# Start of a fused LoRA, attention and two-layer mixture kernel: own semaphores for tables and labels, permuted biases by transfer, another order of the projections

**Profiler page.** One profiled execution on the slowest core, in us unless ns is written; L12 is line 12 of the kernel. 1 busy time (PEld: TensorE's weight loads), 2 busy tenths in 40 slices (PEclk: granted clock), 3 DMA queues, 4 the chain that ended last, 5 costly groups with the idle time before them and its releaser, 6 DMA issues.

```text
span 717.1 us, 15395 instructions
## 1 busy us (share of the span) xinstructions
PE 663.1 (92%) x5594; PEld 495.0 (69%) x5594; DVE 384.1 (54%) x752; ACT 335.7 (47%) x531; POOL 128.4 (18%) x166
## 2 busy tenths in 40 slices
PE   5587979999999999999999999999999999999794
PEld 3245758667687668867687667876687676978683
DVE  4747760667446564557456574466545574343325
ACT  2453427354636364353735356262744546354342
POOL 1111101015001060014200150012500161005000
PEclk9969989999999999999999999999999999999897
DMA  7005305003051131503033040602124030513100
GB/s 252 0 31 193 102 34 203 16 1 134 15 194 58 37 109 56 193 0 117 29 124 125 4 143 10 212 26 80 66 86 162 0 117 16 172 66 132 56 5 16
DMA packets 19835, 60.84 MB, mean 85 GB/s; under 512 B 3220, under 2 KB 3416, under 8 KB 19800
## 3 DMA queue, kind: packets, MB, share of 16 engines
q1 hardware_dynamic: 19080, 60.05, 24.1%
q10 hardware_dynamic: 720, 0.32, 0.2%
HBM read 58.26 MB, written 2.10 MB: 84 GB/s over the span
## 4 chain that ended last, share of the span: by engine, by line
PE 85%; DVE 9%; issue 2%; ACT 2%; DMA 1%; ACTq 0%; POOL 0%; DVEq 0%
PE banks L541 13%; PE banks L691 12%; PE banks L546 11%; PE banks L713 11%; PE banks L542 11%; PE banks L649 8%; PE banks L627 5%; PE banks L609 5%; DVE m_nat L1022 3%; PE banks L732 2%; DVE q_heads L1015 2%; PE banks L632 1%; PE banks L590 1%; PE banks L657 1%; PE banks L596 1%
## 5 line engine op out<-in xcount | busy, mean ns | idle before, releaser
L1056 DVE SCALAR_TENSOR_TENSOR h_lo<-banks,h_hi 128x512 fp32r<-128x512 f32 x160 | 110.4, 690 | 145.7 <-ACT h_hi L848 144.7
L848 ACT ACTIVATE h_hi<-banks 128x512 fp32r<-128x512 f32 x160 | 95.5, 597 | 121.5 <-PE banks L546 118.5
L691 PEld LDWEIGHTS banks<-x,ring 128*128 128x128 f32 x768 | 95.9, 197 | 23.4 <-issue 9.6
L691 PE MATMUL banks<-x,ring 128*128 128x128 f32 x768 | 107.0, 286 | 4.1 <-DVE x L1102 2.8
L713 PE MATMUL banks<-h_ex,ring 128*128 128x128 f32 x768 | 103.5, 278 | 0.0
L713 PEld LDWEIGHTS banks<-h_ex,ring 128*128 128x128 f32 x768 | 94.5, 192 | 4.4 <-issue 2.4
L1022 DVE TENSOR_REDUCE m_nat<-banks 128x8 f32<-128x1024 f32 x64 | 76.5, 1217 | 14.7 <-PE banks L609 14.5
L845 ACT ACTIVATE h_ex<-banks,wab_g 128x512 f32<-128x512 f32 x64 | 44.0, 688 | 85.7 <-PE banks L691 84.8
L809 ACT ACTIVATE probs<-banks 128x1024 f32<-128x1024 f32 x64 | 63.8, 1024 | 36.4 <-PE banks L632 36.3
L541 PE MATMUL banks<-h_hi,sh_hi 128*128 128x512 f32 x160 | 71.7, 448 | 1.0
L541 PE MATMUL banks<-x_hi,sh_hi 128*128 128x512 f32 x160 | 72.3, 452 | 0.0
(11 more groups left out here) (141 smaller groups left out, 905.3 us busy)
## 6 DMA issues: line engine op xcount, KB each, us to landing
ring<-experts SPq DMA_DIRECT2D x96, 512.0 KB, 3.9
ring<-shared SPq DMA_DIRECT2D x5, 512.0 KB, 6.6
x<-xT SPq DMA_DIRECT2D x8, 256.0 KB, 2.6
s<-sT SPq DMA_DIRECT2D x8, 256.0 KB, 4.2
out<-x SPq DMA_DIRECT2D x8, 256.0 KB, 2.1
const<-consts ACTq DMA_DIRECT2D x1, 257.5 KB, 3.8
wraw<-wqkvo SPq DMA_DIRECT2D x1, 256.0 KB
gw_sb<-gw SPq DMA_DIRECT2D x1, 256.0 KB, 3.6
```

The lines of the kernel that those rows point to most:

```text
L691: last = nc.tensor.matmul(bank[:, cc * P:cc * P + P], ring[:, n % RING, cc * P:cc * P + P], src, start=True, stop=True)
L848: nc.scalar.activation(dst, bank_h[u % 2], ACT.Relu).then_inc(act_unit, 1)
L1056: nc.vector.scalar_tensor_tensor(h_lo[:, u % 2], bank_h[u % 2], 0.0, h_hi[:, u % 2].bitcast(F32), ALU.max, ALU.subtract).then_inc(dve_lo, 1)
```

**Timings so far.**

| what | us |
|---|---|
| time, median of 3 | 718.99 (717.95 to 719.49) |
| the profiled execution: its time | 718.97 |
| its span in the trace | 717.1 |
| TensorE busy | 663.1 (92% of the span) |
| VectorE busy | 384.1 (54%) |
| ScalarE busy | 335.7 (47%) |
| GpSimd busy | 128.4 (18%) |

**Reference program.**

```python
def reference(x, lang, side, length, label, ...):
    # 1: low-rank update and embedding, chosen by language
    t = einsum('bsd,brd->bsr', x, lora_A[lang])
    x = x + einsum('bsr,bdr->bsd', t, lora_B[lang]) + lang_embed[lang][:, None, :]
    # 2: attention; 16 heads of 8; query from side, keys from x and from the own position of side
    q  = (side + b_self) @ Wq + bq
    kp = (x + b_prev) @ Wk + bk            # masked: key index < length
    ks = (side + b_self) @ Wk + bk         # one own score per query
    score = concat([q @ kp.T, (q * ks).sum(-1)]) / sqrt(8)
    w = softmax(score)
    x = x + (w[..., :-1] @ (x @ Wv + bv) + w[..., -1:] * (side @ Wv + bv)) @ Wo + bo
    # 3: one labelled expert and two shared networks (128-512-128, relu), gated by a softmax
    # 4: two labelled experts and three shared networks, gated by a softmax
```

**Patch.**

- The tables that the first step waits for are now the language numbers and three columns of the constants. The rest of the constants, the lengths, the bias vectors and four small transfers go on a semaphore of their own, and the labels on another. All of them are issued by ScalarE's queue, five more than before.
- The query and key biases come permuted from memory into `own`, by four transfers of 32 partitions, instead of by a product with a permuted identity (`perm`).
- `proj` now runs q, own keys, own values on TensorE (before: own keys, own values, q), and ScalarE evicts them in that order. This is in the handlers that all groups share.
- The first scores of the first group come ahead of the `self` step, and its even scores sit in the upper banks.
- `pad` (the mask by length) is a step of its own, which in the first group comes behind the biases; there the low half of s comes behind it, and the mask columns for the maxima (`tables`) come behind the second maximum. In the other groups `pad` stands directly behind `lora1`, where its instructions were.

```diff
-START = [a("load"), a("consts"), a("load_s"), a("lora1"), a("stage"), a("natural"), a("split_s"),
-         a("lora2"), a("split_x"), a("biases"), a("proj"), a("self"), p("load"),
-         a("S", 0), a("S", 1), a("M", 0), a("M", 1), a("S", 2), a("M", 2), a("M", 3), a("S", 3), a("M", 4), a("M", 5),
-         *[a("high_w", e) for e in range(5)], a("M", 6), a("M", 7), a("mexp"), *heads(a, "q_heads"), a("mt"), *heads(a, "m_heads"), a("self_sub"), a("self_w"),
+START = [a("load"), a("consts"), a("load_s"), a("lora1"), a("stage"), a("natural"), a("high_s"), a("lora2"),
+         a("split_x"), a("biases"), a("pad"), a("low_s"), a("proj"), p("load"),
+         a("S", 0), a("self"), a("M", 0), a("M", 1), a("S", 1), a("tables"), a("S", 2), a("M", 2), a("M", 3),
+         a("S", 3), a("M", 4), a("M", 5), *[a("high_w", e) for e in range(5)], a("M", 6), a("M", 7), a("mexp"),
+         *heads(a, "q_heads"), a("mt"), *heads(a, "m_heads"), a("self_sub"), a("self_w"),
          a("E", 0), a("X", 0), a("X", 1), a("E", 1), a("AV", 0), a("weights"), a("X", 2), a("X", 3), a("split_w", 0),
...
          a("E", 3), a("AV", 2), a("X", 6), a("X", 7), a("split_w", 2), a("att", 0), a("AV", 3), a("fin", 1),
-         a("rec", 2), a("rec", 3), a("att", 1), p("load_s"), a("wo"), a("split_w", 3), a("split_w", 4), p("lora1")]
+         a("rec", 2), a("rec", 3), a("att", 1), p("load_s"), a("wo"), a("split_w", 3), a("split_w", 4), p("lora1"), p("pad")]
...
-     24.5: [a("rec", 2), a("rec", 3)], 25: [a("att", 1), p("load_s"), p("lora1")], 26: [a("wo")],
+     24.5: [a("rec", 2), a("rec", 3)], 25: [a("att", 1), p("load_s"), p("lora1"), p("pad")], 26: [a("wo")],
...
-        WEIGHTS = [(lora_be[:], loraBe), (wraw[:], wqkvo)]
-        TABLES = [(ints[:, 2], langs), (ints[:, 0], lens), (const[:], consts), (ints[:, 1], labels)]
+        TABLES = [(ints[:, 2], langs), (const[:, 4 * P:4 * P + 3], consts[:, 4 * P:4 * P + 3])]
+        WEIGHTS = [(wraw[:], wqkvo), (lora_be[:], loraBe)]
+        VECS = [(vec[:], vecs)] + [(own[J * DH * g:J * DH * (g + 1)], vecs.rearrange("(n g) c -> g n c", g=G)[g, :, 0:2])
+                                   for g in range(G)]
         LATE_CONSTS = [(gv[:], gate_vecs), (g1_sb[:], g1), (g2_sb[:], g2r), (gw1_sb[:], gw1), (gw2_sb[:], gw2r)]
...
-            odd = b % 2 if isinstance(i, int) and i == 0 else 0
-            return banks[:, G * odd:G * odd + G]
+            upper = b % 2 == 0 and isinstance(i, int) and i == 0
+            return banks[:, G * upper:G * upper + G]
...
-                wait(pool, act_proj, 5 * i + 3)
+                wait(pool, act_proj, 5 * i + 4)
...
-                pe.wait_ge(setup_nat, 3)
-                nc.tensor.matmul(bank_a[0][:, 0:1], wn[:, 0], vec[:, 5:6], start=True, stop=False)
-                nc.tensor.matmul(bank_a[0][:, 0:1], perm[:], vec[:, 0:1], start=False, stop=True)
-                nc.tensor.matmul(bank_a[0][:, 1:3], wn[:, 1], vec[:, 4:6], start=True, stop=False)
-                nc.tensor.matmul(bank_a[0][:, 1:3], perm[:], vec[:, 1:2].broadcast_to([P, 2]), start=False, stop=True)
+                pe.wait_ge(setup_nat, 2)
+                pe.wait_ge(consts_in, 16 * (len(VECS) + 2))
+                nc.tensor.matmul(bank_a[0][:, 0:1], wn[:, 0], vec[:, 5:6], start=True, stop=True)
+                nc.tensor.matmul(bank_a[0][:, 1:3], wn[:, 1], vec[:, 4:6], start=True, stop=True)
                 nc.tensor.matmul(bank_a[0][:, 3:4], wraw[:, 3], vec[:, 2:3], start=True, stop=True).then_inc(setup_pe, 1)
...
                 if isinstance(i, int) and i == 0:
-                    pe.wait_ge(weights_in, 16 * (len(WEIGHTS) + 1))
+                    pe.wait_ge(weights_in, 16 * len(WEIGHTS))
                 wait(pe, dve_adapt, 2 * (i + 1))
...
                     pe.wait_ge(setup_act, 2)
-                    pe.wait_ge(setup_dve, 1)
-
+                    pe.wait_ge(setup_lo, 1)
                 wait(pe, act_x1, i + 1)
...
                 wait(pe, dve_s2_lo, i + 1)
-                for bank, w in ((0, 1), (1, 2), (2, 0)):
+                for bank, w in ((2, 0), (0, 1), (1, 2)):
+                    if isinstance(i, int) and i == 0 and bank == 0:
+                        pe.wait_ge(setup_dve, 1)
                     hi_passes(bank_a[bank][:], w_hi[:, w], w_lo[:, w], flat(s2_hi))
                     lo_pass(bank_a[bank][:], w_hi[:, w], flat(s2_lo)).then_inc(pe_proj, 1)
-                wait(pe, act_proj, 5 * i + 3)
+                wait(pe, act_proj, 5 * i + 4)
                 for b in range(NB):
...
                     wait(pe, dve_k_heads, i + 1)
+                    wait(pe, act_proj, 5 * i + 2)
+                if b == (isinstance(i, int) and i == 0):
                     wait(pe, act_self, i + 1)
...
                 elif isinstance(i, int) and i == 0:
-                    wait(pe, dve_max, 2 * (b - 1))
+                    wait(pe, dve_max, 2 * b - 2)
                 else:
...
                 nc.scalar.dma_start(dst, src).then_inc(tables_in, 16)
-            nc.scalar.dma_start(vec[:], vecs).then_inc(weights_in, 16)
+            nc.scalar.dma_start(const[:, 0:4 * P], consts[:, 0:4 * P]).then_inc(consts_in, 16)
+            nc.scalar.dma_start(ints[:, 0], lens).then_inc(consts_in, 16)
+            for dst, src in VECS:
+                nc.scalar.dma_start(dst, src).then_inc(consts_in, 16)
+            nc.scalar.dma_start(ints[:, 1], labels).then_inc(labels_in, 16)
...
                 act.wait_ge(setup_nat, 2)
+                act.wait_ge(consts_in, 16 * (len(VECS) + 2))
                 nc.scalar.activation(w_hi[:, 0], wn[:, 0], ACT.Copy, scale=SCALE)
...
                 wait(act, pe_proj, 5 * i + 2)
+                nc.scalar.activation(flat(q), bank_a[2][:], ACT.Identity, bias=bias[:, 0:1]).then_inc(act_proj, 1)
+                wait(act, pe_proj, 5 * i + 3)
                 nc.scalar.activation(flat(k_self), bank_a[0][:], ACT.Identity, bias=bias[:, 2:3]).then_inc(act_proj, 1)
-                wait(act, pe_proj, 5 * i + 3)
+                wait(act, pe_proj, 5 * i + 4)
                 nc.scalar.activation(flat(v_self), bank_a[1][:], ACT.Copy).then_inc(act_proj, 1)
-                wait(act, pe_proj, 5 * i + 4)
-                nc.scalar.activation(flat(q), bank_a[2][:], ACT.Identity, bias=bias[:, 0:1]).then_inc(act_proj, 1)
                 wait(act, pe_proj, 5 * i + 5)
...
             c(nc.vector.tensor_copy(langs_f[:], ints[:, 2]))
-            c(nc.vector.tensor_copy(lens_f[:], ints[:, 0]))
-            c(nc.vector.tensor_copy(labels_f[:], ints[:, 1]))
             c.settle()
             c(nc.vector.tensor_scalar(lang_hot[:], langs_f[:], lang_no, None, ALU.is_equal))
-            c(nc.vector.tensor_scalar(key_mask[:], lens_f[:], part_no, None, ALU.is_gt))
             c.settle()
...
-                dve.wait_ge(weights_in, 16 * (len(WEIGHTS) + 1))
+                dve.wait_ge(weights_in, 16 * len(WEIGHTS))
+                natural(wn[:, 1], wraw[:, 1]).then_inc(setup_nat, 1)
                 natural(wn[:, 0], wraw[:, 0]).then_inc(setup_nat, 1)
-                natural(wn[:, 1], wraw[:, 1]).then_inc(setup_nat, 1)
-                natural(perm[:], ident).then_inc(setup_nat, 1)
+                dve.wait_ge(consts_in, 16 * (len(VECS) + 2))
                 c(nc.vector.tensor_reduce(e16[:], ident.rearrange("p (h d) -> p h d", d=DH), AXX, ALU.add))
+                c.settle()
+                c(nc.vector.tensor_reduce(head_mask[:], e16[:].rearrange("p (g j) -> p j g", g=G), AXX, ALU.add))
+                c(nc.vector.tensor_copy(hs[:].rearrange("p (h d) -> p h d", d=DH),
+                                        e16[:].unsqueeze(2).broadcast_to([P, H, DH])))
+                dve.wait_ge(setup_act, 1)
+                c(low(w_lo[:, 1], wn[:, 1], w_hi[:, 1]))
+                nc.vector.scalar_tensor_tensor(w_lo[:, 0], wn[:, 0], SCALE, w_hi[:, 0].bitcast(F32), ALU.mult,
+                                               ALU.subtract).then_inc(setup_lo, 1)
+                dve.wait_ge(setup_act, 2)
+                c(low(w_lo[:, 2], wraw[:, 2], w_hi[:, 2]))
+                c(nc.vector.tensor_copy(lens_f[:], ints[:, 0]))
+                c.settle()
+
+            def tables(i, _):
+
                 c(nc.vector.tensor_reduce(max_mask[:], ident.rearrange("p (g j d) -> p j g d", g=G, j=J)[:, :, :, 0],
...
                 c(nc.vector.tensor_scalar(max_mask[:], max_mask[:], -1.0, None, ALU.mult))
-                c(nc.vector.tensor_reduce(head_mask[:], e16[:].rearrange("p (g j) -> p j g", g=G), AXX, ALU.add))
-                c(nc.vector.tensor_copy(hs[:].rearrange("p (h d) -> p h d", d=DH),
-                                        e16[:].unsqueeze(2).broadcast_to([P, H, DH])))
-                dve.wait_ge(setup_act, 1)
-                c(nc.vector.scalar_tensor_tensor(w_lo[:, 0], wn[:, 0], SCALE, w_hi[:, 0].bitcast(F32), ALU.mult,
-                                                 ALU.subtract))
-                c(low(w_lo[:, 1], wn[:, 1], w_hi[:, 1]))
```

(34 more changed lines are left out.)

**Forecast.** The prediction took the first group as bound by one serial chain, then the maxima, and all later groups by TensorE. It summed 719.0 - 2.7 + 4.8 - 0.4 = 720.7 us, range 717.7 to 723.5.

**After the run.** Change in run time: +0.7%.

| | us |
|---|---|
| before, median of 6 | 719.19 (717.95 to 719.89) |
| after, median of 6 | 724.51 (721.39 to 726.05) |
| ratio | 1.007, 95% interval 1.0055 to 1.0086 |
| span of the profiled execution, before and after | 717.1 and 723.1 |

For the experiments the kernel before was timed again, at 719.43 us (median of 13; one more execution, at 1086.93 us and a granted clock of 0.56, is left out), and the ratios there are against that.

The account below looks back on a forecast made before the run.

Parts of the forecast that it names:

- The later groups: Seven later groups, TensorE-bound: the product waits for the own values' eviction, 0.69 us more each, 4.8 in all, 0.4 allowed as absorbed.
- The first table: Start of first group: with langs alone as table, adapt waits for the low-rank product until 6.1, 2.3 us earlier.
- The first transfers: Start of first group: the column masks wait for six small transfers, put at about 8.5 us.
- The table load: First group, ahead of x1: the prediction put x1 near 10.2 us and named no load of ScalarE's activation table.
- The gain at the start: First group: the maxima, which set the pace from there, end about 2.7 us earlier.
- the sign: Whole kernel: slightly slower, 720.7 us from 719.0; slower by over 0.2% given chance 0.52.
- the main term: Seven later groups: own values projected last and evicted fourth delay the product into the same bank, 4.8 us in all.
- The way in which it might have become faster: Transfers land by 7.5, start gains 4, VectorE waits swallow half the bubbles (2.4): 717.4 us; faster by over 0.2% 0.18.

**Why the kernel became slower, and by more than forecast.**

The main cause is the new order of the projections in the code that all groups share. The product of x and Wv writes the bank of the own values and waits until ScalarE has evicted them. They were projected second of three over the side input, and their eviction was out as TensorE finished q; now they are projected last and evicted fourth in a row. TensorE's idle time before that product went from 3.0 to 7.9 us in the seven later groups, 0.7 in each. With this order alone put into the kernel before, it took 724.29 us, as much as the changed kernel (724.51); with only the own values back in second place, the changed kernel took 717.57, faster than before (ratio 0.9974, interval 0.9964 to 0.9984).

Point by point:

- **The later groups.** The prediction put 0.69 us on each of seven groups, 4.8 in all, less 0.4 that engines behind it may absorb: 4.4. The mechanism and the size of the bubble were right: the product stands 2.76 us behind the keys' eviction instead of 2.05, 0.71 more. Nothing of it was absorbed: with the order alone in the kernel before, groups 3 to 8 lost 0.71 each, and putting the own values back into second place gave 0.72 in each. The sum of 4.4 was met partly by luck (0.7 in the second group and 3.7 in the six others), as the rest of the change gives back 0.10 in each of those six. The prediction has no such term, and where the 0.10 comes from was not separated.
- **The first table.** It expected that the first step, freed from the labels, would wait for the low-rank product until 6.1 instead of running at 8.36. This was right: the instruction that had stood at 8.36 ran at 6.11, behind that product.
- **The first transfers.** It expected the six small transfers near 8.5; the last landed at 9.09. ScalarE's queue issues one transfer every 0.48 us; the fourth bias transfer was issued at 4.53 and was in 4.56 us later. This part was 0.6 off.
- **The table load.** This step failed by omission. Before, ScalarE's load of its activation table was hidden under the transfers:

```profile
3.11 1.28 ACT L759 ACT_TABLE_LOAD   x1 [3.11 <-issue]
```

With the wait for the transfers put ahead of the first activation, it ran from 9.16 to 10.44, on the path. So x1 (x behind the low-rank update) came at 11.82, not 10.2. With the wait moved behind the three copies that don't need the transfers, the load ran at 5.61 and the way from the landing to x1 fell from 2.73 to 1.39 us. The Trainium skill, "ScalarE: Activation LUTs", section "What ACT_TABLE_LOAD costs", states about 1283 ns for the load itself; the 1.28 us here agree.

- **The gain at the start.** It was put at 2.7 by the end of the maxima and measured 0.7 (33.06 against 33.73). Of the 2.0 that are missing, x1 accounts for 1.6. The way from x1 to the first scores took 10.3 instead of 10.0 (11.82 to 22.12), and the third maximum stands 2.89 behind the first (23.26 to 26.15) where two maxima take 2.35, 0.54 lost instead of 0.4.
- **The granted clock of TensorE.** The prediction had no term for it. It acts in four places, once for the changed kernel and three times against it, 1.9 us in all. In each place the same matmuls are compared, by their time in the chain of waits (start us, us, what), first before, then after.

The first place is the attention of the first group. The 64 products of the softmax weights and the values:

```profile
44.26 3.39 PE banks L649 x64
```

```profile
43.30 2.30 PE banks L657 x64
```

The granted clock from 44 to 46 us was 0.50 before and 0.97 after. With 0.3 more in a few matmuls ahead of them, the gain rose from 0.7 to 2.1 by the last GpSimd step of the attention (56.87 against 58.92). The second place is the output projection of the first group, where the gain fell to 1.2 (clock from 58 to 61 us: 1.00 and 0.50):

```profile
59.70 1.14 PE banks L657 x2
```

```profile
57.64 1.99 PE banks L665 x2
```

The third is the first network matmuls. From x2 of the first group (x behind the attention) to the keys of the second it is 9.0 us before and 10.5 after. Before:

```profile
65.25 1.13 PE banks L571 x2
66.37 0.89 PE banks L691 x8
67.27 0.89 PE banks L713 x8
```

After:

```profile
63.97 1.48 PE banks L576 x2
65.45 1.71 PE banks L699 x8
67.16 1.36 PE banks L721 x8
```

The same 18 matmuls took 2.91 us and then 4.55. The granted clock from 65 to 69 us (the number behind the busy times), before and after:

```profile
65.00:69.00 4.00, 3.75 (x27) 3.27 (x28) 2.63 (x5) 2.31 (x5) 1.27 (x1) 1.00 0.96 299
```

```profile
65.00:69.00 4.00, 4.00 (x23) 3.75 (x22) 2.57 (x5) 1.11 (x2) 0.00 (x1) 0.62 0.80 263
```

This 1.5 comes with the new start and not with the order: with the new order in the kernel before, the stretch took 9.0 us, and in the changed kernel with the own values back in second place 10.6. But it isn't in every kernel with the new start; with the own values back and ScalarE's wait moved behind its copies as well, x2 of the first group came 1.5 us earlier than in the changed kernel, and the stretch took 9.0 again. The fourth is 16 network matmuls in the second group, before and after:

```profile
100.32 2.77 PE banks L691 x16
```

```profile
101.39 3.71 PE banks L699 x16
```

This 0.94 does not belong to the order as such. The 16 took 3.71 with the new order in the kernel before and 2.85 in the changed kernel with the own values in second place, but 3.71 again where those were in second place and the start was earlier still.

The lowered level is 1.2 of 2.4 GHz. Before the fourth place TensorE had been waiting for VectorE, 0.62 us busy in the 4 up to 98 in the kernel before. The Trainium skill, "TensorE: Matmul & The Clock Gate", section "What's actually happening", says that the throttled clock is the default and that activity releases it. The rows of the kernel before agree: the clock was at 0.51 from 98 to 102 us, where TensorE had set in again (3.77 us busy), and at 1.00 from 102 to 106. The mean granted clock is the same in both kernels (0.973 and 0.974); the lowered stretches are not longer, they fall on matmuls that others wait for. What decides how a shift of the work by a few tenths moves a lowered stretch onto it was not separated.

The 6.0 us of the profiled execution then add up: -0.7 at the end of the first maxima, 1.9 of clock (-1.4, 0.85, 1.5 and 0.94), 5.0 for the exposed evictions (0.7 in the second group, 4.3 in the six others), -0.6 given back in those six by the rest of the change, and 0.4 in the second group and behind the last mark, whose cause stays open. The forecast of 720.7 had the sign and the main term. It failed on the gain at the start, 2.7 forecast and 0.7 measured, mostly because ScalarE's table load came onto the path, and by having no term for 1.9 of clock. The way in which it might have become faster, a start that gains 4 and half of the bubbles absorbed, did not come: the start gained 0.7, and the bubbles were absorbed not at all.

**What to carry to other kernels.**

Before reordering steps in shared code for the sake of the first pass, look at which buffer each step writes next. Where a bank is written twice, put as much work as possible between its two uses, and count every eviction that stands in the queue ahead of its own; here one exchange of two steps was worth 6.9 us in 724. A wait put ahead of an engine's first activation also holds back its table load; put it ahead of the first instruction that reads the data. And where TensorE waits for others in a start, count a moved start as uncertain by the clock: the same two matmuls took 1.14 or 1.99 us, the same 64 took 3.39 or 2.30.

**What the runs showed of the hardware.**

The last of four transfers of 0.2 KB each, issued on ScalarE's queue at 4.53 us beside loads of 256 KB, took 4.4 to 5.2 us from its issue to its landing, in one execution each of four kernels with the same order of issues (4.56, 4.47, 5.21, 4.41). The landing decides the start of these kernels, and it varied by 0.8 us among these four executions. The table load of ScalarE was hidden where it stood ahead of the first wait on transfers, at 3.11 before and at 5.61 with that wait moved behind three copies. Behind the wait its 1.28 us lay on the path.
